# A graph kernel on one core: two decoder layers computed by node halves, and part of the attention moved under them

## The chip, the cores and the metric

The kernel runs on one core of a Trainium2 chip. The metric is the device time of one execution in microseconds. Before the change the median of three runs is 590.27 us (589.01 to 590.64). The execution that the profiler recorded took 589.99 us.

## The reference, cut to what matters

512 nodes with 256 features and 16384 edges with 512 features. A message network of three layers runs over the edges, its outputs are summed per node, and then a decoder of three layers runs over the nodes. The change touches the second and third layer of the decoder, the two norms behind them, and the attention over the eight heads of each node that follows.

```python
m = gelu(h_E @ m0_w + m0_b); m = gelu(m @ m1_w + m1_b); m = gelu(m @ m2_w + m2_b)
dh = segment_sum(m, src_idx, 512) / 30
h = layer_norm(h_V + dh, ln1_g, ln1_b)
d = gelu(h @ d0_w + d0_b)            # 256 -> 1024
d = gelu(d @ d1_w + d1_b)            # 1024 -> 1024
d = d @ d2_w + d2_b                  # 1024 -> 256
x = layernorm(x + layer_norm(h + d, ln2_g, ln2_b))
Q, K, V = x @ Wq, x @ Wk, x @ Wv     # each [512, 8 heads, 32]
score = softmax(einsum('nhd,ngd->nhg', Q, K) / sqrt(32))
x1 = einsum('nhg,ngd->nhd', score, V)
attn_out = segment_sum(x1[dst] * x1[src], dst, 512)
h = layernorm(x + attn_out @ O_w + O_b)
h = layernorm(h + relu(h @ f1_w + f1_b) @ f2_w + f2_b)
# then a GRU cell of h with itself, a residual and a last norm
```

All of it is in float32.

## The kernel before, in words

Every engine has its own program, written out by hand in the order in which it runs; the engines wait for one another on counting semaphores. There is no scheduler. Nodes lie on 128 partitions, so the 512 nodes are four chunks (`NC = 4`) and two halves of two chunks each (`NODE_HALF`). Names: PE is the matrix engine, DVE the vector engine, ACT the scalar engine, POOL the general one, SP the engine that only starts DMAs.

The edge stage takes the first 400 us or so, then come the last sums of the edges and the first norm. The change does not move any compute instruction there.

The first decoder layer (`d0`, L1597) makes 1024 features of the nodes, transposed (features on partitions, nodes along the row), in 8 tiles for each node half. Its results are split in two parts for the next layer: ACT writes the gelu twice, once in full (`d_T`) and once rounded (`d_hi`), and DVE subtracts (`rest_gelu`, L1130) to get the rest (`d_lo`). The weights of the second layer are split the same way, one column block `m` at a time: ACT rounds it (`round_d1w`, L662), DVE takes the rest (`rest_d1w`, L1125). Each product is then three matmuls: high by high, high by rest, rest by high.

The second layer (`d1`, L1635) has 8 output tiles of 128 features by all 512 nodes, each the sum of 8 × 3 matmuls with 512 columns: 192 matmuls. The third (`d2`, L1647) makes rows, 128 nodes by 256 features for each chunk: 4 × 8 × 3 = 96 matmuls with 256 columns. It begins when all eight `d1` tiles have been through the gelu.

Behind it DVE and POOL do two norms in a row for each node half (`sums_and_stats`, `moments`, `between_norms`): DVE has the sums and statistics, POOL the inverse square root (`inverse_std`, L513). The result `xp` is turned by PE (L1586), copied by ACT (L656), and multiplied with the attention weights (`qkv`, L1666). The attention of a chunk is made of DVE instructions over 128 × 2048 elements: the products of q and k (L1229, L1287), their sum over the 32 features of a head, the softmax, the products with v (L1267, L1297), and their sum over the eight heads. For chunks 0 to 2 PE does the sums, as matmuls with the identity matrix as the moving operand (`add_up`, L1676); for chunk 3 DVE does them (L1290, L1298). Then PE gathers the attention results over the edges with matmuls against edge counts (`gather`, L1687), and the rest of the layer follows.

`keep_warm` (L1549) issues matmuls of the identity with itself into a bank nobody reads.

Two groups of DMAs stand around this: the bias and norm rows (`rows`, one row of the input copied to all partitions), and the weights of the later layers. SP starts them in the order of its program, each behind a wait.

## Time and profile before

| what | value |
|---|---|
| median of three runs | 590.27 us |
| the profiled execution | 589.99 us |
| its span, first to last instruction | 587.8 us |
| what lies around the span | 2.19 us |
| PE busy | 98% of the span |
| DVE busy | 79% of the span |
| ACT busy | 63% of the span |
| second decoder layer on PE | 447.1 to 490.5 us |
| third decoder layer on PE | 490.5 to 502.0 us |
| norms and attention up to the last gathers | 502.0 to 539.8 us |
| from the last gathers to the end | 539.8 to 587.8 us |

A timeline row gives the start and the length of an instruction. Instructions of one engine overlap by a little: two DVE instructions that don't depend on one another start about 0.07 us earlier than the length says, and one that waits for the one before it starts about 0.03 us later. PE lengths overlap far more, because matmuls are pipelined; for PE the distance between starts is what counts, and the chain of waits gives it (a row of the chain with its count, divided).

### The profile page before, as it was taken

The numbers are of one execution on the slowest core, as the hardware profiler recorded it, in microseconds if no ns is written. First come the engines' busy times: TensorE is split into PE (matmuls) and PEld (weight loads), VectorE is DVE, ScalarE is ACT, GpSimd is POOL, SyncE is SP. The second block draws the span as 40 slices with busy tenths as digits, with TensorE's granted clock in tenths as the row PEclk, the third lists the DMA queues.
The fourth block names the chain that finished last, engine by engine and source line by source line (L and its number), as shares of the span: only waits on it lengthen the run. The fifth ranks groups of instructions, "written<-read, shape, count | busy, mean of one in ns | idle before, by whom it ended". The sixth has DMA issues, their size and how long they took to land.

```text
span 587.8 us, 8621 instructions
## 1 busy us (share of the span) xinstructions
PE 574.4 (98%) x3043; PEld 487.9 (83%) x3043; DVE 461.8 (79%) x792; ACT 369.2 (63%) x566; POOL 226.1 (38%) x212
## 2 busy tenths in 40 slices
PE   7999999999999999999999999999999999999995
PEld 6788888888888888888888888888888889677863
DVE  4996497778778887788998889879866566898767
ACT  5876786777778767777776678767366344221342
POOL 4065677556666544545544555530000010200101
PEclk9999999999999999999999999999999999999999
DMA  8265487385576627556553875323163304000001
GB/s 292 85 202 195 144 286 220 101 285 172 172 204 209 205 89 248 155 160 209 165 182 117 322 241 176 115 91 84 54 261 134 124 28 144 0 2 0 1 0 37
DMA packets 34505, 86.88 MB, mean 148 GB/s; under 512 B 3872, under 2 KB 23200, under 8 KB 29856
## 3 DMA queue, kind: packets, MB, share of 16 engines
q1 hardware_dynamic: 27264, 67.09, 36.3%
q0 software_dynamic: 6912, 19.10, 8.6%
q8 instruction: 26, 0.43, 0.3%
q10 hardware_dynamic: 288, 0.13, 0.1%
q14 instruction: 15, 0.12, 0.1%
HBM read 66.69 MB, written 19.62 MB: 147 GB/s over the span
## 4 chain that ended last, share of the span: by engine, by line
PE 86%; DVE 8%; ACT 2%; issue 2%; POOL 1%; DMA 1%; POOLq 0%; ACTq 0%
PE ps L1417 28%; PE ps L1477 10%; PE ps L1635 7%; PE ps L1483 5%; PE ps L1459 5%; PE ps L1520 5%; PE ps L1455 5%; PE ps L1454 4%; PE ps L1597 3%; PE ps L1676 2%; PE ps L1522 2%; PE ps L1762 1%; PE ps L1647 1%; PE ps L1666 1%; DVE hi_pack L920 1%
## 5 line engine op out<-in xcount | busy, mean ns | idle before, releaser
L503 POOL DMA_INDIRECT sorted_rows<-m,place x120 | 167.1, 1393 | 150.7 <-ACT m L565 122.7
L548 ACT ACTIVATE m_hi<-ps,cols 128x512 fp32r<-128x512 f32 x128 | 88.6, 692 | 66.7 <-PE ps L1417 40.7
L889 DVE TENSOR_TENSOR m_lo<-m_out,m_hi 128x512 fp32r<-128x512 f32 x128 | 88.4, 692 | 50.6 <-ACT m_out L550 47.8
L1417 PE MATMUL ps<-x_lo,w_hi 128*128 128x512 f32 x244 | 95.4, 391 | 0.0
L1417 PE MATMUL ps<-x_hi,w_hi 128*128 128x512 f32 x244 | 95.4, 391 | 0.0
L1417 PE MATMUL ps<-x_hi,w_lo 128*128 128x512 f32 x244 | 95.1, 390 | 0.0
L550 ACT ACTIVATE m_out<-ps,cols 128x512 f32<-128x512 f32 x128 | 88.5, 691 | 0.0
L763 DVE TENSOR_TENSOR x_lo<-x_raw,x_hi 128x1024 fp32r<-128x1024 f32 x62 | 73.1, 1218 | 5.4 <-ACT x_hi L542 5.4
L1477 PE MATMUL ps<-w_lo,m_hi 128*128 128x256 f32 x256 | 64.2, 283 | 0.0
L1477 PE MATMUL ps<-w_hi,m_hi 128*128 128x256 f32 x256 | 64.0, 282 | 0.0
L565 ACT ACTIVATE m<-m_in 128x512 f32<-128x512 f32 x64 | 39.5, 635 | 38.9 <-DVE m_in L902 38.9
L542 ACT ACTIVATE x_hi<-x_raw 128x1024 fp32r<-128x1024 f32 x62 | 62.3, 1061 | 0.0
L513 POOL TENSOR_TENSOR norm_cols<-norm_cols 128x2 f32<-128x2 f32 (+1 forms) x15 | 11.4, 758 | 117.1 <-DVE norm_cols L1069 117.1
L1417 PEld LDWEIGHTS ps<-x_hi,w_lo 128*128 128x128 f32 x244 | 45.8, 188 | 9.8
L920 DVE TENSOR_SCALAR hi_pack<-iota,sorted_raw 128x256 fp32r<-128x256 f16 x144 | 53.3, 407 | 0.0
L1417 PEld LDWEIGHTS ps<-x_hi,w_hi 128*128 128x128 f32 x244 | 45.9, 188 | 8.8
L902 DVE TENSOR_TENSOR m_in<-ps,m2b 128x512 f32<-128x512 f32 x64 | 41.2, 685 | 15.2 <-PE ps L1483 15.0
L1417 PEld LDWEIGHTS ps<-x_lo,w_hi 128*128 128x128 f32 x244 | 45.9, 188 | 8.4
L1520 PE MATMUL ps<-hi_pack,src_hot 128*128 128x512 f32 x144 | 52.4, 400 | 0.0
L1454 PE MATMUL ps<-m_hi,w_hi 128*128 128x512 f32 x128 | 50.1, 391 | 0.2 <-ACT m_hi L548 0.2
L1455 PE MATMUL ps<-m_hi,w_lo 128*128 128x512 f32 x128 | 50.2, 392 | 0.0
L1477 PEld LDWEIGHTS ps<-w_lo,m_hi 128*128 128x128 f32 x256 | 49.0, 191 | 1.2
(252 smaller groups left out, 1143.0 us busy)
## 6 DMA issues: line engine op xcount, KB each, us to landing
x_raw<-in_edges_dram SPq DMA_DIRECT2D x31, 1024.0 KB, 6.1
sorted_raw<-sorted_rows SPq DMA_DIRECT2D x24, 647.5 KB, 4.5
sorted_raw<-sorted_rows SPq DMA_DIRECT2D x6, 518.0 KB, 4.0
d_w<-in_d_dram SPq DMA_DIRECT2D x3, 1024.0 KB, 8.9
d_w<-in_d_dram SPq DMA_DIRECT2D x1, 3072.0 KB, 9.7
rows<-in_rows_dram SPq DMA_DIRECT2D x1, 2176.0 KB, 8.3
sorted_rows<-m,place POOLq DMA_INDIRECT x120, 4.7
w_raw<-in_w_dram SPq DMA_DIRECT2D x4, 256.0 KB, 5.5
```

The costliest lines, as they stand in the source:

```text
L503: pool.indirect_dma_start(out=sorted_d, out_offset=bass.IndirectOffsetOnAxis(ap=place[:, at:at + 1], axis=0), in_=m2[:, b % 2, t], in_offs ...
L542: nc.scalar.activation(x_hi[:, b % 2, K_HALF[h]], x_raw[:, b % 2, K_HALF[h]], ACT.Copy).then_inc(x_hi_done, 1)
L548: nc.scalar.activation(out_hi[:, m], ps[:, bank], ACT.Gelu, bias=col(bias, m)).then_inc(hi_signal, 1)
L550: nc.scalar.activation(m_out[:, m], ps[:, bank], ACT.Gelu, bias=col(bias, m)).then_inc(signal, 1)
L763: nc.vector.tensor_tensor(x_lo[:, b % 2, ks], x_raw[:, b % 2, ks], x_hi[:, b % 2, ks].bitcast(F32), ALU.subtract).then_inc(x_lo_done, 1)
L889: nc.vector.tensor_tensor(lo[:, m], m_out[:, m], hi[:, m].bitcast(F32), ALU.subtract).then_inc(done, 1)
L920: nc.vector.tensor_scalar(pack_hot[:, q % 2, t], iota[:, 0:2 * P], near, unit, ALU.is_equal, ALU.mult)
L1417: last = nc.tensor.matmul(out, left, right, start=(k == 0 and i == 0), stop=(k == KE - 1 and i == 2))
L1454: nc.tensor.matmul(out, w(1, k, m, w_hi), m0_hi[:, k], start=(k == 0), stop=False, skip_group_check=True)
L1455: nc.tensor.matmul(out, w(1, k, m, w_lo), m0_hi[:, k], start=False, stop=False, skip_group_check=True)
L1477: nc.tensor.matmul(out, m1_hi[:, k, e], part[:, at:at + H], stop=False, skip_group_check=True, start=(k == 0 and part is w_hi and t % 2 == 0))
L1520: nc.tensor.matmul(group_both[:, g], hot, hi_pack[:, q % 2, t], start=False, stop=False, skip_group_check=True)
```

## The change

It does six things.

- The second and third decoder layers run by node halves: second layer of half 0 (all 8 tiles, 256 columns), third layer of half 0, second layer of half 1, third layer of half 1. The rounded weights of all 8 column blocks are now kept (`d1w_hi`, `d1w_lo` with `KD` blocks instead of two), so the second half finds them; blocks are rounded three tiles ahead instead of two.
- PE turns chunks 0 and 1 of the attention input and multiplies them with the attention weights between matmuls of the second layer of half 1. DVE does both chunks' attention there, and now does the sums of these chunks itself instead of PE. Only chunk 2 (`ADDED`) is still summed by PE.
- The two norms are done chunk by chunk, also on POOL.
- The rows of bias and scale are laid out anew, and the nine that are needed first are loaded in front of the third layer's weights; the others and the GRU weights come behind the counts. Their additions move behind the first products of chunk 2 and into the last layers' norms.
- ACT turns the weights for chunk 2 alone between two gelus, and does the exponentials of chunks 0 and 1 in the middle of its gelus.
- `keep_warm` products stand around the turns of chunks 2 and 3, and 14 of them before the last `add_up`.

```diff
-for _name, _n in (("ln1_g", H), ("ln1_b", H), ("d2_b", H), ("ln2_g", H), ("ln2_b", H), ("O_b", H),
-                  ("t_ln1_w", H), ("t_ln1_b", H), ("f2_b", H), ("t_ln2_w", H), ("t_ln2_b", H),
-                  ("b_ih", 3 * H), ("b_hh", 3 * H)):
+for _name, _n in (("b_ih", 3 * H), ("b_hh", 3 * H), ("t_ln2_w", H), ("t_ln2_b", H),
+                  ("ln1_g", H), ("ln1_b", H), ("d2_b", H), ("ln2_g", H), ("ln2_b", H), ("O_b", H),
...
-        SCORE_BANK, OUT_BANK = (2, 6, 2), (3, 1, 0)
+        SCORE_BANK, OUT_BANK = 3, 0
+        ADDED = 2
         D0_BANK = (0, 1, 6, 7)
-        D1_BANK = (4, 5, 2, 3)
+        D1_BANK = (3, 4, 5)
...
             sp.dma_start(d1_w[:, D1_FIRST:].rearrange("p a b -> p (a b)"), d1_d[:, D1_FIRST * D:]).then_inc(d1_loaded, 16)
-            for dst, src in ((w_ih, wih_d), (w_hh, whh_d)):
-                sp.dma_start(dst[:].rearrange("p a b -> p (a b)"), src).then_inc(gru_loaded, 16)
+            sp.dma_start(rows[:, LATE_ROWS:], rows_d[:, LATE_ROWS:].to_broadcast([P, NROWS - LATE_ROWS])).then_inc(rows_loaded, 16)
             sp.wait_ge(d0_done, 2 * KD)
             sp.dma_start(d2_w, d2_d.rearrange("p (a b) -> p a b", b=H)).then_inc(d2_loaded, 16)
             sp.wait_ge(count_step, 1 + 4 * COUNTS)
-            sp.dma_start(rows[:], rows_d.to_broadcast([P, NROWS])).then_inc(rows_loaded, 16)
+            sp.dma_start(rows[:, 0:LATE_ROWS], rows_d[:, 0:LATE_ROWS].to_broadcast([P, LATE_ROWS])).then_inc(late_rows_loaded, 16)
+            for dst, src in ((w_ih, wih_d), (w_hh, whh_d)):
+                sp.dma_start(dst[:].rearrange("p a b -> p (a b)"), src).then_inc(gru_loaded, 16)
             sp.wait_ge(d1_done, KD)
             for dst, src in ((wqk, wqk_d), (wv, wv_d)):
                 sp.dma_start(dst[:].rearrange("p a b -> p (a b)"), src).then_inc(qkv_loaded, 16)
+            sp.wait_ge(d1_done, 2 * KD)
...
+                first, second = NODE_HALF[half]
+                for c in (first, first, second, second):
+                    inverse_std([c])
...
+            def gelu_1_out(half, m):
+
+                i = 2 * KD + half * KD + m
+                act.wait_ge(d1_done, half * KD + m + 1)
+                if half and m == 0:
+                    act.wait_ge(d2_done, 2)
+                gelu_split_out(i, d1_bank(half, m), col("d1_b", m), d1_hi[:, m])
+
+            round_d1w(2)
             for m in range(KD):
-                act.wait_ge(d1_done, m + 1)
-                gelu_split_out(2 * KD + m, ps[:, D1_BANK[m % 4]], col("d1_b", m), d1_hi[:, m])
-                if m + 2 < KD:
-                    round_d1w(m + 2)
-                if m in (3, 4):
+                gelu_1_out(0, m)
+                if m + 3 < KD:
...
+            gelu_1_out(1, 0)
+            chunk_columns(0)
+            qkv(0)
+            gelu_1_out(1, 1)
+            chunk_columns(1)
+            qkv(1)
+            gelu_1_out(1, 2)
+            gelu_1_out(1, 3)
+            exponential(0, 2, 1)
+            gelu_1_out(1, 4)
+            gelu_1_out(1, 5)
             nc.scalar.activation(wqk_turned[:].rearrange("p k (t d h) -> p (k t) d h", t=2, h=HEADS),
...
+            gelu_1_out(1, 6)
+            gelu_1_out(1, 7)
             nc.scalar.activation(top[:, 0:1], cols[:, 0:1], ACT.Exp, scale=0.0)
...
+            rows_after(1, "ln1_g", None, bias_row(0), hats[0])
+            sum_and_stats(0)
+            first = norms[0]
+            ln2_bias(1)
+            between_norms(0, first)
+            sum_and_stats(1)
+            attention_in(0, first + 1)
+            rest_gelu_1(1, 0)
+            between_norms(1, first + 2)
+            attention_in(1, first + 3)
+            summed_scores(0)
+            rest_gelu_1(1, 1)
+            summed_scores(1)
+            less_top(0, 2)
+            rest_gelu_1(1, 2)
+            rest_gelu_1(1, 3)
+            softmax(0, 2, 1)
+            make_out_terms(0)
+            rest_gelu_1(1, 4)
+            sum_out_terms(0)
+            dve.wait_ge(x1_ready, 1)
+            make_out_terms(1)
+            rest_gelu_1(1, 5)
+            rest_gelu_1(1, 6)
+            sum_out_terms(1)
+            rest_gelu_1(1, 7)
+
+            sum_and_stats(2)
+            first = norms[0]
+            link(nc.vector.tensor_scalar(two_ones[0:33], ident[0:33], 0.0, None, ALU.mult))
+            for at in (0, 32):
+                nc.vector.tensor_scalar(two_ones[at:at + 1], ident[at:at + 1], 0.0, 1.0, ALU.mult, ALU.add).then_inc(b_split, 1)
+            between_norms(2, first)
+            sum_and_stats(3)
+            attention_in(2, first + 1)
+            between_norms(3, first + 2)
...
+            def layer_d1(half, between):
+
+                for m in range(KD):
+                    n = half * KD + m
+                    if n >= 3:
+                        pe.wait_ge(gelu_out, 2 * KD + n - 2)
+                    if half == 0:
+                        pe.wait_ge(d1w_split, m + 1)
+                    cols_m = slice(m * P, (m + 1) * P)
+                    for k in range(KD):
+                        if m == 0:
+                            pe.wait_ge(gelu_split, half * KD + k + 1)
+                        ops = passes(d1w_hi[:, k, cols_m], d1w_lo[:, k, cols_m], d0_hi[half][:, k], d0_lo[half][:, k])
+                        for i, (a, b) in enumerate(ops):
+                            last = nc.tensor.matmul(d1_bank(half, m), a, b, start=(k == 0 and i == 0), stop=(k == KD - 1 and i == 2),
+                                                    skip_group_check=True)
+                        if k < KD - 1 and (m, k) in between:
+                            between[m, k]()
+                    last.then_inc(d1_done, 1)
+
+            def layer_d2(half):
+
+                pe.wait_ge(d2w_split, 2)
+                for c in NODE_HALF[half]:
+                    for k in range(KD):
+                        if c == NODE_HALF[half][0]:
+                            pe.wait_ge(gelu_split, 2 * KD + half * KD + k + 1)
+                        e = slice((c % 2) * P, (c % 2 + 1) * P)
+                        ops = passes(d1_hi[:, k, e], d1_lo[:, k, e], d2w_hi[:, k], d2w_lo[:, k])
+                        for i, (a, b) in enumerate(ops):
+                            last = nc.tensor.matmul(d2_rows(c), a, b, start=(k == 0 and i == 0),
+                                                    stop=(k == KD - 1 and i == 2), skip_group_check=True)
+                    last.then_inc(d2_done, 1)
+
+            layer_d1(0, {})
+            layer_d2(0)
+            layer_d1(1, {(1, 2): lambda: turn_chunk(0), (1, 5): lambda: qkv(0),
+                         (2, 0): lambda: turn_chunk(1), (2, 4): lambda: qkv(1)})
+            layer_d2(1)
+            keep_warm(4, 4)
+            turn_chunk(2)
+            keep_warm(2, 4)
+            qkv(2)
+            turn_chunk(3)
+            keep_warm(2, 4)
+            qkv(3)
+
+            def add_up(c, bank, ready):
+
+                pe.wait_ge(prod_ready, ready)
+                for j in range(HEADS):
                     last = nc.tensor.matmul(ps[:, bank, 0:H], ident[:], prod[c][:, j * H:(j + 1) * H],
-                                            start=(j == 0), stop=(j == parts - 1))
+                                            start=(j == 0), stop=(j == HEADS - 1))
```

What stands on PE directly behind the third layer before: the warm products, the turns, and the attention weights of the first chunk (`xp` is the attention's input, `act_T` its turned copy, `wqk_turned` the weights of q and k).

```order
L1647 MATMUL ps<-d2w_hi,d_lo 128x256
L1549 MATMUL ps<-ident 128x128 x4
L1586 MATMUL ps<-ident,xp 128x128 [waits hat_ready]
L1586 MATMUL ps<-ident,xp 128x128
L1586 MATMUL ps<-ident,xp 128x128 [waits hat_ready]
L1586 MATMUL ps<-ident,xp 128x128
L1666 MATMUL ps<-wqk_turned,act_T 128x512 [waits act_ready,wqk_ready,qkv_loaded]
L1666 MATMUL ps<-wqk_turned,act_T 128x512 [waits act_ready]
L1666 MATMUL ps<-wv,act_T 128x256 [waits act_ready] x2
```

After the change the first of these multiplications stands on PE inside the second tile of the second layer of half 1 (`d1w_hi` are its weights, `d_hi` the nodes' features).

```order
L1749 MATMUL ps<-d_hi,d1w_hi 128x256
L1749 MATMUL ps<-d_lo,d1w_hi 128x256
L1749 MATMUL ps<-d_hi,d1w_lo 128x256
L1731 MATMUL ps<-wqk,act_T 128x512 [waits act_ready,wv_ready,qkv_loaded]
L1731 MATMUL ps<-wqk,act_T 128x512 [waits act_ready]
L1731 MATMUL ps<-wv_turned,act_T 128x256 [waits act_ready] x2
L1749 MATMUL ps<-d_hi,d1w_hi 128x256
L1749 MATMUL ps<-d_lo,d1w_hi 128x256
L1749 MATMUL ps<-d_hi,d1w_lo 128x256
L1749 MATMUL ps<-d_hi,d1w_hi 128x256
```

So the turn and four matmuls of chunk 0 have moved in front of some 150 matmuls of the second layer and the whole of the third layer's second half.

DVE has the attention of the first chunks behind the second norm before (`prod` are products over 128 × 2048 elements, `qk_rows` is q and k).

```order
L1229 TENSOR_TENSOR prod<-qk_rows 128x1024 [waits qkv_out]
L1080 TENSOR_SCALAR xp<-res,mean_var,norm_cols 128x256 [waits rstd_ready]
L1080 TENSOR_SCALAR xp<-res,mean_var,norm_cols 128x256
L1229 TENSOR_TENSOR prod<-qk_rows 128x1024 [waits qkv_out]
L1229 TENSOR_TENSOR prod<-qk_rows 128x2048 [waits qkv_out]
L1235 TENSOR_REDUCE probs<-ps 128x64 [waits prod_summed]
L1251 TENSOR_REDUCE top<-probs 128x8 [waits dve_step]
L1252 TENSOR_TENSOR probs<-probs,top 128x64 [waits dve_step]
L1259 TENSOR_REDUCE total<-probs 128x8 [waits exp_done]
L1260 RECIPROCAL total<-total 128x8 [waits dve_step]
```

After the change it has them between the differences that the second layer's second half needs (`d_lo<-d_T,d_hi`; `hat` now holds q and k of chunks 0 and 1, `d_w` the products).

```order
L1261 TENSOR_TENSOR d_w<-hat 128x2048 [waits qkv_out]
L1262 TENSOR_REDUCE probs<-d_w 128x64 [waits dve_step]
L1178 TENSOR_TENSOR d_lo<-d_T,d_hi 128x256 [waits gelu_out,dve_step]
L1261 TENSOR_TENSOR d_w<-hat 128x2048 [waits qkv_out]
L1262 TENSOR_REDUCE probs<-d_w 128x64 [waits dve_step]
L1275 TENSOR_REDUCE top<-probs 128x16 [waits dve_step]
L1276 TENSOR_TENSOR probs<-probs,top 128x128 [waits dve_step]
L1178 TENSOR_TENSOR d_lo<-d_T,d_hi 128x256 [waits gelu_out] x2
L1283 TENSOR_REDUCE total<-probs 128x16 [waits exp_done]
L1284 RECIPROCAL total<-total 128x16 [waits dve_step]
L1285 TENSOR_TENSOR probs<-probs,total 128x128 [waits dve_step]
```

The sums over features are a DVE instruction now (L1262), and the two chunks share one softmax.

The third place is PE around the last sum. Before, the gathers of chunks 0 and 1 (L1687) stand directly in front of it (L1676), and three other sums in front of those; here are the last rows:

```order
L1687 MATMUL ps<-x,count 128x256 [waits x1_out]
L1687 MATMUL ps<-x,count 128x256
L1687 MATMUL ps<-x,count 128x256 [waits x1_out]
L1687 MATMUL ps<-x,count 128x256
L1676 MATMUL ps<-prod,ident 128x256 [waits prod_ready]
L1676 MATMUL ps<-prod,ident 128x256 x7
L1687 MATMUL ps<-x,count 128x256 [waits x1_out]
L1687 MATMUL ps<-x,count 128x256
L1687 MATMUL ps<-x,count 128x256 [waits x1_ready]
```

After, only the sum of chunk 2's scores is left in front of the gathers of chunks 0 and 1 (L1797), and warm products (L1626) stand behind these:

```order
L1626 MATMUL ps<-ident 128x128 x14
L1786 MATMUL ps<-prod_late,ident 128x256 [waits prod_ready]
L1786 MATMUL ps<-prod_late,ident 128x256 x7
L1797 MATMUL ps<-x,count 128x256 [waits x1_out]
L1797 MATMUL ps<-x,count 128x256
L1797 MATMUL ps<-x,count 128x256 [waits x1_ready]
L1797 MATMUL ps<-x,count 128x256
L1797 MATMUL ps<-x,count 128x256 [waits x1_out]
L1797 MATMUL ps<-x,count 128x256
```

Of the six sums that PE did before (44 matmuls of L1676) two are left (16 matmuls of L1786), and 14 warm products stand directly ahead of the last one.

## Rows read from the trace of the kernel before

**Rows 1.** The page: the chain that ended last, by engine.
```profile
PE 86%; DVE 8%; ACT 2%; issue 2%; POOL 1%; DMA 1%; POOLq 0%; ACTq 0%
```

**Rows 2.** Busy us by stretch: PE, PEld, DVE, ACT, POOL; clock; DMA; GB/s.
```profile
447.10:490.50 43.40, 43.40 (x193) 35.90 (x192) 27.37 (x36) 18.14 (x27) 2.50 (x2) 1.00 0.21 76
...
490.50:502.00 11.50, 11.50 (x97) 11.48 (x96) 7.14 (x22) 5.45 (x6) 0.94 (x2) 1.00 0.54 184
...
502.00:539.80 37.80, 35.99 (x154) 27.22 (x152) 34.00 (x50) 8.05 (x20) 2.73 (x3) 1.00 0.00 1
```

**Rows 3.** The chain that ended last, 447 to 555: start us, us, what.
```profile
447.12 43.56 PE ps L1635 x192
...
490.68 5.77 PE ps L1647 x48
...
518.20 5.16 PE ps L1666 x16
...
531.36 0.30 DVE top L1251
...
533.28 2.30 DVE prod L1267
...
535.63 3.73 PE ps L1676 x16
...
539.39 0.39 ACT x L715
...
539.82 2.86 PE ps L1687 x12
...
554.66 0.44 PE ps L1586 x4
```

**Rows 4.** Timeline of PE: start us, us, instruction, count.
```profile
502.03 1.05 PE L1549 MATMUL ps<-ident 128*128 128x128 f32 x8
...
504.27 1.95 PE L1666 MATMUL ps<-wqk_turned,act_T 128*128 128x512 f32 x4 [0.57 <-ACT act_T L656]
```

**Rows 5.** Timeline of ACT, 440 to 508.
```profile
440.25 0.47 ACT L668 ACTIVATE d_T<-ps,cols 128x256 f32<-128x256 f32 x1
...
503.75 0.66 ACT L656 ACTIVATE act_T<-ps 128x256 f32<-128x256 f32 x2 [5.52 <-PE ps L1586]
...
504.42 1.28 ACT L718 ACT_TABLE_LOAD   x1
...
505.72 0.20 ACT L718 ACTIVATE top<-cols 128x1 f32<-128x1 f32 x1
...
507.13 0.60 ACT L698 ACTIVATE qk_rows<-ps 128x512 f32<-128x512 f32 x1 [1.21 <-PE ps L1666]
```

**Rows 6.** Timeline of DVE, 499 to 548.
```profile
499.65 0.48 DVE L1200 SCALAR_TENSOR_TENSOR res<-res,norm_cols,x_rows 128x256 f32<-128x256 f32 x1
...
521.70 2.28 DVE L1229 TENSOR_TENSOR prod<-qk_rows 128x2048 f32<-128x2048 f32 x1
...
529.04 2.29 DVE L1290 TENSOR_REDUCE probs<-f_T 128x64 f32<-128x2048 f32 x1
...
545.43 0.43 DVE L1314 BATCH_NORM_STATS2 stats<-res 128x6 f32<-128x256 f32 x1
...
547.30 0.15 DVE L1069 TENSOR_SCALAR norm_cols<-mean_var 128x1 f32<-128x1 f32 x1
...
548.22 0.41 DVE L1080 TENSOR_SCALAR hat<-res,mean_var,norm_cols 128x256 f32<-128x256 f32 x1 [0.45 <-POOL norm_cols L513]
```

**Rows 7.** DMA issues: tensor, count, KB, us from issue to landing.
```profile
w_hh<-in_whh_dram SPq DMA_DIRECT2D x1, 768.0 KB, 12.6
...
wv<-in_wv_dram SPq DMA_DIRECT2D x1, 256.0 KB, 4.0
```

**Rows 8.** PE before its clock was up, and after.
```profile
7.45 1.05 PE L1434 MATMUL ps<-x_hi,w_lo 128*128 128x512 f32 x2
...
11.06 0.62 PE L1434 MATMUL ps<-x_hi,w_lo 128*128 128x512 f32 x2
```

More of the change, by code:

```diff
@@ L36 @@
 KD = D // P
+NH = N // 2
 NC = N // P
@@ L667, in gelu_split_out, with chunk_columns @@
                     act.wait_ge(gelu_split, i - 3)
-                nc.scalar.activation(d_T[:, i % 4, 0:hi.shape[-1]], out, ACT.Gelu, bias=bias)
+                nc.scalar.activation(d_T[:, i % 4], out, ACT.Gelu, bias=bias)
                 nc.scalar.activation(hi, out, ACT.Gelu, bias=bias).then_inc(gelu_out, 1)
+            def chunk_columns(c):
+                turned[0] += 1
+                act.wait_ge(hat_turned, turned[0])
+                at = (c % 2) * P
+                for k in range(KH):
+                    nc.scalar.activation(act_T[:, k, c * P:(c + 1) * P], turned_bank(c // 2, k)[:, at:at + P],
+                                         ACT.Copy).then_inc(act_ready, 1)
             act.wait_ge(early_loaded, 48)
@@ L691, in _ @@
                     nc.scalar.activation(d2w_hi[:, ks], d2_w[:, ks], ACT.Copy).then_inc(d2w_hi_done, 1)
-            act.wait_ge(bias_sums, 5)
-            for out, at in ((b_hi_lo[0:33, 0:3 * H], span("b_ih")), (b_hi_lo[0:33, 3 * H:], (span("b_hh")[0] + 2 * H, span("b_hh")[1]))):
-                nc.scalar.activation(out, rows[0:33, slice(*at)], ACT.Copy).then_inc(b_hi_done, 1)
             def qkv(c):
-                act.wait_ge(qkv_done, c + 1)
-                nc.scalar.activation(qk_rows[:, c], ps[:, c % 2], ACT.Copy).then_inc(qkv_out, 1)
-                nc.scalar.activation(v_rows[:, c], ps[:, 4 + c % 2, 0:H], ACT.Copy).then_inc(qkv_out, 1)
@@ L1269, in _ @@
-            dve.wait_ge(d2_done, NC)
-            variance(NODE_HALF[1])
-            score_products(0, slice(0, DH // 2))
-            dve.wait_ge(rstd_ready, norms[0])
-            hats_written(1, lambda c: normed(res, xp, c))
-            score_products(0, slice(DH // 2, DH))
-            score_products(1)
-            for c in range(2):
-                scores(c, c + 1)
-                less_top(c, c + 1)
-                softmax(c, c + 1, c + 1)
-                if c == 0:
-                    made = step(out_products(0))
@@ new lines, in _ @@
+            dve.wait_ge(late_rows_loaded, 16)
+            ih, hh = (rows[0:33, at:at + 2 * H] for at in (span("b_ih")[0], span("b_hh")[0]))
+            nc.vector.tensor_tensor(ih, ih, hh, ALU.add).then_inc(gate_bias_sum, 1)
+            summed_scores(NC - 1)
+            dve.wait_ge(prod_summed, 1)
+            part_sums = ps[:, SCORE_BANK, 0:H].rearrange("p (d r) -> p r d", d=4)
+            link(nc.vector.tensor_reduce(probs[:, ADDED].rearrange("p h g -> p (h g)"), part_sums, AX_X, ALU.add))
@@ L1300, in _ @@
+            sum_out_terms(NC - 1)
             dve.wait_ge(hat_ready, hats[0])
@@ L1651, in _, with turn_chunk @@
-            keep_warm(4, 0)
-            turned = [turn_rows(xp, 0), None]
-            pe.wait_ge(qkv_loaded, 32)
-            pe.wait_ge(wqk_ready, 1)
+            def turn_chunk(c):
+                hats[0] += 1
+                pe.wait_ge(hat_ready, hats[0])
+                at = (c % 2) * P
+                for k in range(KH):
+                    last = nc.tensor.transpose(turned_bank(c // 2, k)[:, at:at + P], xp[:, c, k * P:(k + 1) * P], ident[:])
+                last.then_inc(hat_turned, 1)
+                acts[0] += KH
+                turned_at[c] = acts[0]
@@ L1664, in qkv @@
                     for k in range(KH):
-                        pe.wait_ge(act_ready, turned[c // 2] - KH + k + 1)
-                        last = nc.tensor.matmul(ps[:, bank, 0:width], act_T[:, k, c * P:(c + 1) * P], weights[:, k],
-                                                start=(k == 0), stop=(k == KH - 1))
-                last.then_inc(qkv_done, 1)
-            def add_up(c, bank, ready, counts, parts=HEADS):
-                for j in range(parts):
-                    if j * len(counts) % parts == 0:
-                        pe.wait_ge(ready, counts[j * len(counts) // parts])
+                        pe.wait_ge(act_ready, turned_at[c] - KH + k + 1)
@@ new lines, in qkv @@
+                        last = nc.tensor.matmul(out, act_T[:, k, c * P:(c + 1) * P], weights[:, k], start=(k == 0),
+                                                stop=(k == KH - 1))
+                    last.then_inc(qkv_done, 1)
+            def layer_d1(half, between):
[3 more added lines that the diff above has]
+                        pe.wait_ge(gelu_out, 2 * KD + n - 2)
+                    if half == 0:
+                        pe.wait_ge(d1w_split, m + 1)
+                    cols_m = slice(m * P, (m + 1) * P)
+                    for k in range(KD):
[8 more added lines that the diff above has]
+                    last.then_inc(d1_done, 1)
```

379 lines of the change are left out of this document (180 added, 199 removed).

## The prediction

> **What bounds the kernel now.** I read the share of each engine in the chain of waits first: PE 86%, DVE 8% [rows 1]. Then busy time by stretch: in the second and third decoder layer (447.1 to 502.0) PE never stops, while DVE works 27.4 of 43.4 us and 7.1 of 11.5; behind them, from 502.0 to 539.8, PE is busy 36.0 and DVE 34.0 of 37.8 us [rows 2]. So two engines are full in the attention, and DVE is half free just before it. Then the chain in order of time, for what follows what [rows 3], and the timelines for single lengths [rows 4 to 6]. The mark for everything below is 539.82, the start of the last gathers [rows 3]. What follows it stays the same work, so the span moves by as much as this mark.
>
> **The change, step by step.** Lengths of DVE and ACT below are start to start: a row's length less 0.07 us where the next instruction doesn't depend on it, plus 0.03 where it does.
>
> 1. Second layer by halves. Before: 43.56 us for 192 matmuls of 512 columns, 0.227 each. The third layer has 256 columns: 5.77 us for 48, 0.120 each [rows 3]. The new second layer has 384 of those: 384 × 0.120 = 46.1, **+2.5 us**. From below: half of 0.227 is 0.1135, +0. I take 0.120, as the row has the same shape and also a new stationary block each time. The third layer stays at 11.5.
>
> 2. Weights rounded ahead. A tile now takes 24 × 0.120 = 2.88 us, and beside it ACT has two gelus (0.47 each [rows 5], 0.83 until the second is out) and one rounding of about 1 us, DVE the difference (0.35), the weights' rest (about 1.15) and a count (about 1.1): 2.6 of 2.88. It fits. The last split of the third layer's weights ends about 470.4 where PE asks at 470.0: **+0.4 us**.
>
> 3. Turns and q, k, v of chunks 0 and 1 between the matmuls. A chunk's turn is half of 0.44, its q, k, v half of 5.16 [rows 3]: 2 × (0.22 + 2.58) = **5.6 us** longer on PE. Second layer of half 1: 447.0 + 46.1 + 5.8 (third layer, half 0) + 0.4 + 5.6 = ends at **504.8**.
> Do its inputs come in time? Third layer, chunk 0, is out at 473.3. DVE needs sum and statistics 1.2, the wait for POOL 0.9 (a `norm_cols` at 547.30, the user at 548.22 [rows 6]), between the norms 1.75 (two instructions of 0.48, statistics 0.43 [rows 6] and 0.3), then chunk 1's sums, and writes `xp` of chunk 0 at 478.9; PE asks at 480.1. Chunk 1: 483.5 against 485.1. The attention weights' DMA starts behind the eighth tile at 470.0 and takes 4.0 [rows 7]; the GRU weights ahead of it landed 12.6 us after issue behind 3 MB of others [rows 7] and now start near 462. ACT asks near 475, PE at 481.4. No stall.
>
> 4. Attention of chunks 0 and 1 on DVE. A product over 2048 takes 2.28, a sum over 2048 takes 2.29 [rows 6], linked 2.32. Chunk 0's q and k are copied (0.60 [rows 5]) at 484.0: product and sum to 488.6, a difference, wait for chunk 1's q and k at 489.3, to 494.0, top 0.6, two differences to 495.2. Exp: table load 1.28, back to gelu 1.28 [rows 5]; the first starts with no wait behind the gelu of tile 3, so exp is there at 495.9. Softmax 0.9; then products, a difference, sum, products (504.2), two differences, sum (507.1), last difference **507.5**. PE asks for it 7 × 0.36 behind 504.8, at 507.3: **+0.2 us**. Third layer of half 1 ends at 510.8 (chunk 2 at 507.9), which is 8.8 us later than the 502.0 of before. So DVE has no slack here: each us that it is late from here on costs one.
> In the trace of before, the table load ends at 505.70 and its function starts at 505.72, and the load itself starts 0.01 us behind the activation before it [rows 5]: a switch costs 1.3 us. The Trainium skill (ScalarE: Activation LUTs, What ACT_TABLE_LOAD costs) gives 1283 ns plus a drain of about 1380 ns for each switch; by that rule exp would come 1.4 us later, and the end with it. The trace agrees with the first number and shows none of the second.
>
> 5. What stays exposed. Chunk 2: out 508.1, sum and statistics 509.3, POOL 510.1, between 511.85; chunk 3's sums 513.05, `xp` of 2 at 513.5, chunk 3 between the norms to 515.6, `xp` of 3 at 516.9. PE turns chunk 2 at 513.7, ACT copies 0.7, q and k 1.72 and copy: 516.85. Products of chunk 2: 516.9 to 519.1, bias 0.6. Chunk 3: turned 517.15, q and k 519.6, copied 520.4; product and sum 525.1; sums of chunk 2 from PE 0.4; from the top to the first products 1.92 (531.36 to 533.28 [rows 3]): 527.4; products of chunk 2: **529.7**. Two products and a sum more: chunk 3's result at 534.2.
> PE: sum of scores 520.4 to 523.9, four gathers of 0.86 to 527.3, 14 warm products. Four cost 1.05 us at most [rows 4], so 14 take 3.1 to 3.2: 530.5. They outlast the products that the sum waits for by 0.8 us. The last sum then starts at 530.5 instead of 535.63, and sum, copy and handover take 4.19 (535.63 to 539.82 [rows 3]): **534.7**.
>
> The mark moves from 539.8 to 534.7: **−5.1 us**. Before, 49.3 us lay between the end of the second layer and the mark; now, from 504.8, 29.9. That is 19.4 us less, against 14.3 us by which the second layer ends later (490.5 to 504.8). Behind the mark the moved pieces (bias rest 0.9, GRU weights 2 × 0.7) go into DVE waits of 1.2 us or more for the last layers' matmuls, and are cost at nothing; without that cover they cost 2.3 us. The rows' DMA and POOL's single norms have no one who waits.
>
> Profiled execution 589.99 − 5.1 = 584.9; it stood 0.28 under the median of 590.27, so **585.2 us**.
>
> **The rivals.**
> *A: DVE is the bound under the layers.* Step 4 has 31 us of DVE work with 0.2 us of slack at its end, and nothing measured interleaving it. For it: every late copy of q, k or v adds one to one, and a switch of tables that holds exp up by 1.4 us would be one such delay (586.6 by itself; I give it 0.05 of the chance of A). Against it: all lengths are from rows of the same shapes. Losing 1.5 to 3 us: 586.7 to 588.2.
> *B: PE loses its clock in the gaps (slower).* Now PE idles at most 0.57 us there [rows 4]. After, it has some 1.8 us without work ahead of chunk 2's turn, and short ones behind it. At the start of the trace a pair of 512-column matmuls lasts 1.05 us at 7.45 and 0.62 at 11.06 [rows 8], 0.42 and 0.23 from start to start: 1.2 against 2.4 GHz. If PE falls to 1.2 GHz at 512 and stays until the scores' sum, q and k of chunk 3 come 5.3 us later and the sum outlasts DVE by 3.3 more: −5.1 + 8.6 = +3.5, so 593.8. It decides from the point where the low clock lasts until chunk 3's q and k are copied, which alone eats the gain. Against it: PE works most of this stretch, and 8 warm products stand in it.
> The Trainium skill (TensorE: Matmul & The Clock Gate, HAM oscillation) says that idle gaps put the array back to half its clock; the idles that I reckon here are short, so I keep this a rival only.
> *C: the attention isn't hidden, as its inputs come late.* `xp` of chunk 0 has 1.2 us, the attention weights' DMA some 5. If PE waits 4 us at the first turn, the end is 4 us later: 589.2, no change. Against it: the sums of step 3.
>
> **How the numbers follow.** Forecast (583.5 to 586.5) 0.60, A 0.20, B 0.07, C 0.05, and 0.08 for a larger gain: 0.1135 us for each matmul of step 1 would give 582.7. The range 582.6 to 588.5 leaves out B, C and a piece of A. This kernel's runs can tell 0.3%, 1.8 us. Faster by more than that (under 588.5): 0.88. Same (to 592.0): 0.06. Slower: 0.06.
>
> **What would show it.** Second-layer matmuls 0.120 us apart; PE without a gap until 504.8, then one under 0.5 us in the third layer's first chunk; DVE nearly full from 484 to 507; table loads of 1.28; the last sum starting right behind the warm products near 530.5; the mark at 534.7. I am wrong if PE waits in the second layer of half 1, if identity sums or q, k, v take double their length behind 511, or if DVE waits for weights.

## The result, and the profile after

The changed kernel takes 583.81 us in the median of four runs (583.55 to 585.65), beside 589.65 us (589.01 to 590.64, four runs) for the kernel before: a ratio of 0.9907, with a 95% interval of 0.9887 to 0.9927. Forecast were 585.2 us. The profiled execution took 583.78 us; its span is 581.9 us, 5.9 less than the 587.8 of before. Measured a second time, in a later set of six runs, the same kernel has a median of 585.91 us (583.12 to 586.18). Why its executions fall into two groups is the main thing that the experiments below are about.

Busy us by stretch, with the columns of [rows 2], for the three stretches that now correspond: both halves of the second layer and the first half of the third, the second half of the third, and what follows up to the last gathers.

```profile
446.50:503.60 57.10, 56.78 (x453) 54.46 (x452) 49.69 (x76) 30.73 (x56) 2.69 (x4) 1.00 0.21 79
503.60:509.90 6.30, 6.00 (x51) 5.80 (x49) 5.31 (x13) 2.33 (x4) 0.59 (x1) 1.00 0.60 209
509.90:533.90 24.00, 21.74 (x114) 17.46 (x112) 21.05 (x29) 4.48 (x12) 1.74 (x3) 1.00 0.00 0
```

Before, DVE was busy 27.4 of 43.4 us and 7.1 of 11.5 us in the two layers [rows 2]; now it is busy 49.7 of 57.1 and 5.3 of 6.3. The stretch behind the layers has shrunk from 37.8 to 24.0 us. The layers themselves have grown from 54.9 to 63.4 us, by 8.5.

The chain that ended last (start us, us, what), to be laid beside [rows 3]:

```profile
446.56 19.81 PE ps L1749 x168
...
468.21 1.24 DVE d2w_lo L1228
...
469.50 6.02 PE ps L1765 x48
...
480.70 2.58 PE ps L1731 x8
...
486.00 2.58 PE ps L1731 x8
...
506.12 0.42 DVE d_lo L1178
...
506.59 0.63 PE ps L1765 x3
...
533.92 2.86 PE ps L1797 x12
```

The mark, the start of the last gathers, is at 533.92 instead of 539.82. The second layer starts at 446.56 instead of 447.12, which is no effect of the change: over the traces of kernels that share this edge stage that start lies anywhere from 445.96 to 447.50. From the start of the second layer to the mark it is 87.36 us now and 92.70 before, so 5.3 us of the 5.9 belong to the change and 0.56 to the scatter of that start. From the mark to the end it is 48.0 us in both. The bias additions and the GRU weights' DMAs that moved there cost nothing.

DVE under the layers (timeline: start us, us, instruction, count, idle before and what ended it):

```profile
483.09 2.29 DVE L1261 TENSOR_TENSOR d_w<-hat 128x2048 f32<-128x2048 f32 x1 [0.54 <-ACT hat L737]
...
488.38 2.29 DVE L1261 TENSOR_TENSOR d_w<-hat 128x2048 f32<-128x2048 f32 x1 [0.23 <-ACT hat L737]
...
503.93 2.28 DVE L1300 TENSOR_REDUCE x<-d_w 128x256 f32<-128x2048 f32 x1
506.12 0.41 DVE L1178 TENSOR_TENSOR d_lo<-d_T,d_hi 128x256 fp32r<-128x256 f32 x1
507.25 0.42 DVE L1236 TENSOR_TENSOR res<-ps,skip 128x256 f32<-128x256 f32 x1 [0.71 <-PE ps L1765]
...
526.79 2.29 DVE L1359 TENSOR_TENSOR prod_late<-probs,v_late 128x2048 f32<-128x2048 f32 x1
```

Eight instructions of 2.28 or 2.29 us stand between 483.1 and 506.2, between the differences that PE needs. ACT's switch to the exponential and back:

```profile
493.36 1.28 ACT L743 ACT_TABLE_LOAD   x1
494.66 0.31 ACT L743 ACTIVATE probs<-probs 128x128 f32<-128x128 f32 x1
494.99 1.28 ACT L690 ACT_TABLE_LOAD   x1
496.28 0.48 ACT L690 ACTIVATE d_T<-ps,cols 128x256 f32<-128x256 f32 x1
```

And PE behind the layers:

```profile
509.92 1.05 PE L1626 MATMUL ps<-ident 128*128 128x128 f32 x8
512.70 0.44 PE L1710 MATMUL ps<-ident,xp 128*128 128x128 f32 x2 [1.73 <-DVE xp L1125]
...
513.60 1.96 PE L1731 MATMUL ps<-wqk_turned,act_T 128*128 128x512 f32 x4
...
526.71 3.29 PE L1626 MATMUL ps<-ident 128*128 128x128 f32 x28
529.83 3.62 PE L1786 MATMUL ps<-prod_late,ident 128*128 128x256 f32 x16
```

Three things matter here: PE is without work for 1.73 us ahead of the turn of chunk 2; the multiplications with q's and k's weights behind it take 1.96 us in this execution; and the last sum starts right behind the 14 warm products (28 entries), 0.75 us after the products of chunk 2 that it needs (526.79 + 2.29 = 529.08).

### The profile page after: what moved, and what is told of

Read it like the earlier page. It is cut to its first block, busy times and chain, and to the rows that moved or that the text cites. A ratio compares the mean times of both kernels' runs of the same rounds, so it can differ in the third digit from the quotient of the medians.

```text
span 581.9 us, 9019 instructions
## 1 busy us (share of the span) xinstructions
PE 567.1 (97%) x3215; PEld 490.2 (84%) x3215; DVE 471.7 (81%) x801; ACT 375.4 (64%) x585; POOL 226.4 (39%) x216
## 4 chain that ended last, share of the span: by engine, by line
PE 85%; DVE 8%; ACT 3%; issue 2%; DMA 2%; POOL 0%; POOLq 0%; SPq 0%; ACTq 0%
PE ps L1494 28%; PE ps L1554 10%; PE ps L1749 5%; PE ps L1560 5%; PE ps L1536 5%; PE ps L1597 5%; PE ps L1532 5%; PE ps L1531 5%; PE ps L1674 3%; PE ps L1599 2%; PE ps L1731 2%; PE ps L1797 1%; PE ps L1786 1%; PE ps L1865 1%; PE ps L1765 1%
## 5 line engine op out<-in xcount | busy, mean ns | idle before, releaser
L535 POOL TENSOR_TENSOR norm_cols<-norm_cols 128x1 f32<-128x1 f32 (+1 forms) x19 | 12.7, 670 | 140.6 <-DVE norm_cols L1114 140.6
```

## The experiments

Each kernel below is the changed one with the edit shown. Every median stands beside runs of the kernel before on the same chip, whose medians were 589.58, 589.61 and 589.47 us in the three sets. Traces are compared from the start of the second layer, since that start varies.

### The attention of chunks 0 and 1 behind the layers

```diff
-            layer_d1(1, {(1, 2): lambda: turn_chunk(0), (1, 5): lambda: qkv(0),
-                         (2, 0): lambda: turn_chunk(1), (2, 4): lambda: qkv(1)})
+            layer_d1(1, {})
             layer_d2(1)
-            keep_warm(4, 4)
+            turn_chunk(0)
+            keep_warm(2, 4)
+            qkv(0)
+            turn_chunk(1)
...
+            keep_warm(60, 4)
```

ACT and DVE are reordered to match: DVE takes the two chunks behind the second norm of chunk 3.

> The changed kernel (layers by halves, chunk by chunk norms, the sums of chunks 0 and 1 on DVE), but the turns, q, k and v of chunks 0 and 1 on PE and their attention on DVE stand behind the third layer of half 1; PE has 60 warm products there. Theory (the gain is DVE's attention under the layers): the second layer ends 5.6 us earlier (498.0), xp of chunk 3 is there at 509.9 instead of 516.0, then eight DVE instructions of 2.32 us, 0.6 and 1.3 for the softmax follow until 530.5, and the rest as now until the last gathers: mark at 547 to 548 instead of 533.9, time 597, 1.3% slower than the kernel before. Rival (the gain comes from the norms by chunks and from fewer sums on PE): not slower than the kernel before, 588 to 590.

Measured: 598.41 us (597.18 to 598.62), ratio 1.0145 (1.0127 to 1.0162). DVE's timeline, one row of PE's, and the end of the chain:

```profile
509.52 2.28 DVE L1257 TENSOR_TENSOR d_w<-hat 128x2048 f32<-128x2048 f32 x1
...
527.76 2.29 DVE L1296 TENSOR_REDUCE x<-d_w 128x256 f32<-128x2048 f32 x1
530.08 2.29 DVE L1338 TENSOR_TENSOR prod_late<-qk_late 128x2048 f32<-128x2048 f32 x1
...
532.43 5.41 PE L1783 MATMUL ps<-prod_late,ident 128*128 128x256 f32 x16 [2.18 <-DVE prod_late L1338]
...
548.34 2.86 PE ps L1794 x12
```

The block of two chunks lies bare for 20.5 us (509.52 to 530.05), and the mark moves to 548.34. So the gain comes from where DVE's attention stands, and the rival (norms by chunks, fewer sums on PE) is out: with both of these in place the kernel is 8.8 us slower than the one before. Some 1.8 us of that is not DVE's block but PE's clock: PE idles 2.18 us ahead of the sum of chunk 2's scores, and this sum, which is in the chain, takes 5.41 us instead of 3.62. The run doesn't show what the halves cost alone, as DVE still does the sums here that PE did before; no version leaves them on PE. The norms by chunks and the moved rows have no run of their own either.

### Weights rounded two tiles ahead

```diff
-            round_d1w(2)
             for m in range(KD):
                 gelu_1_out(0, m)
-                if m + 3 < KD:
-                    round_d1w(m + 3)
+                if m + 2 < KD:
+                    round_d1w(m + 2)
```

DVE's half of the splitting (`rest_d1w`) is moved likewise.

> The changed kernel, but the second layer's weights are rounded two tiles ahead again instead of three. Theory: a tile of half the nodes takes PE only 2.83 us, and from the end of a tile to the finished rest of the block two tiles on there are 3.27 us (gelu from 452.26, rounding to 454.05, rest to 455.31 behind a tile end at 452.06), so PE waits about 0.5 us at every other tile of the first half: +1.4 us in all (at most 6 x 0.5 = 2.9), and PE gaps in front of the tiles in the trace. Rival: the extra distance was not needed, the difference is within 0.3 us and PE has no gap.

Measured: 586.72 us (585.70 to 586.89), ratio 0.9946 (0.9932 to 0.9961). The chain:

```profile
445.96 2.85 PE ps L1747 x24
...
450.65 1.24 DVE d1w_lo L1172
...
451.94 3.11 PE ps L1747 x24
...
456.89 1.24 DVE d1w_lo L1172
...
458.26 3.08 PE ps L1747 x24
...
470.77 1.33 PE ps L1763 x9
```

PE now waits for a block's split at every second tile. From the second layer's start to the third layer it takes 24.81 us, against 22.94 (446.56 to 469.50) with three tiles ahead: 1.9 us, where 1.4 were expected. The median lies 2.9 us over that of the changed kernel's first measurement. The rest is the matter of the clock below: in this kernel's profile PE idles 1.73 us ahead of chunk 2's turn, q and k of chunk 2 take 3.29 us instead of 1.96, and the mark stands 90.92 us behind the second layer's start instead of 87.36, which is 1.9 + 1.7.

### DVE's last difference ahead of the last sum

```diff
-            sum_out_terms(1)
             rest_gelu_1(1, 7)
+            sum_out_terms(1)
```

> The changed kernel with the last difference of the second layer (the one that PE waits 0.4 us for) ahead of the last sum of chunk 1 on DVE. Theory A (the wait costs its length): PE's gap in the third layer goes and the end comes 0.4 us earlier, span 581.5. Theory B (DVE is the bound there, not PE): the gap goes, but DVE now waits for the gelu before its sum and reaches chunk 2's sum at the same time as before, 507.25 to 507.3; the span does not move beyond 0.1 us, apart from what the stretch before it varies.

Measured: 585.16 us (583.99 to 585.97), ratio 0.9922 (0.9903 to 0.9942). Timelines of DVE and PE:

```profile
504.70 0.42 DVE L1178 TENSOR_TENSOR d_lo<-d_T,d_hi 128x256 fp32r<-128x256 f32 x1 [0.68 <-ACT d_hi L691]
505.04 2.28 DVE L1300 TENSOR_REDUCE x<-d_w 128x256 f32<-128x2048 f32 x1
507.24 0.42 DVE L1236 TENSOR_TENSOR res<-ps,skip 128x256 f32<-128x256 f32 x1
...
512.69 0.44 PE L1710 MATMUL ps<-ident,xp 128*128 128x128 f32 x2 [2.25 <-DVE xp L1125]
...
513.58 3.53 PE L1731 MATMUL ps<-wqk_turned,act_T 128*128 128x512 f32 x4
```

PE's wait in the third layer goes, and the layer ends at 509.38 instead of 509.92. But DVE takes up chunk 2's rows at 507.24, as before (507.25). In the changed kernel DVE idles 0.71 us just ahead of that, until PE has finished these rows, and PE had waited for DVE's difference. Here DVE idles 0.68 us earlier, for ACT's gelu, and the sum of 2.28 us that now stands behind the difference lasts until chunk 2's rows are taken up. So this order gains nothing, as theory B said: it moves DVE's idle time and takes none away. It doesn't show that PE's wait is free in every order; the changed kernel's chain runs through it (DVE `d_lo` at 506.12, PE at 506.59, DVE at 507.25). The half microsecond that PE gains only makes its next gap longer, and in this execution q and k of chunk 2 took 3.53 us instead of 1.96. The mark stands 88.89 us behind the second layer's start, 1.5 us later than in the changed kernel.

### Fewer warm products, or none

Three kernels: ten warm products instead of 14 ahead of the last sum; none there; none behind the third layer at all.

```diff
-            keep_warm(14, 1)
+            keep_warm(10, 1)
```

> The changed kernel with 10 warm products instead of 14 ahead of the last sum. Theory: in the changed kernel the products of chunk 2 are there at 529.08 and PE begins the last sum at 529.83, behind the warm products; with four of 0.22 us less it begins when the products come, 529.1, and everything behind it is 0.7 to 0.8 us earlier: span 581.2. Rival: something else holds the gathers (chunk 3's result at 533.61 is there 0.3 us before they start), then only 0.3 us are gained: 581.6.

> The changed kernel without the 14 warm products ahead of the last sum. Theory (the gap needs no filling): PE is idle for 2.2 us, the matmuls behind keep their distance of 0.216 us, and the last sum begins at 529.1: span 581.2, as with 10. Rival (the clock falls in the gap): the 16 parts of the last sum come 0.43 us apart instead of 0.216, the sum lasts 3.5 us longer, the span is 584.6 or more.

```diff
-            keep_warm(4, 4)
...
-            keep_warm(2, 4)
...
-            keep_warm(2, 4)
...
-            keep_warm(14, 1)
```

> The changed kernel without any warm products behind the third layer (4, 2, 2 and 14). Theory: PE now idles some 2.7 us ahead of chunk 2's turn, 0.7 before its q and k, 0.7 before chunk 3's, and 2.2 before the last sum, and keeps its clock: span 581.2, as without the 14 alone. Rival (PE falls to 1.2 GHz at the longest idle): q and k of chunks 2 and 3 take 3.4 us each instead of 1.7, the scores' sum 6.9 instead of 3.45: 5 to 9 us more, span 587 to 591.

Measured: 584.39 us (582.87 to 585.67, six runs), 584.90 us (584.56 to 587.20, five runs) and 587.21 us (584.65 to 587.59, four runs). PE of the first, with ten:

```profile
526.99 2.39 PE L1626 MATMUL ps<-ident 128*128 128x128 f32 x20
529.42 3.72 PE L1786 MATMUL ps<-prod_late,ident 128*128 128x256 f32 x16
```

PE of the second, without the 14:

```profile
514.23 3.42 PE L1731 MATMUL ps<-wqk_turned,act_T 128*128 128x512 f32 x4
...
531.47 5.41 PE L1786 MATMUL ps<-prod_late,ident 128*128 128x256 f32 x16 [2.27 <-DVE prod_late L1359]
```

PE of the third, without any:

```profile
512.45 0.69 PE L1710 MATMUL ps<-ident,xp 128*128 128x128 f32 x2 [2.63 <-DVE xp L1125]
513.60 3.75 PE L1731 MATMUL ps<-wqk_turned,act_T 128*128 128x512 f32 x4 [0.46 <-ACT act_T L699]
```

With ten products the last sum starts 82.56 us behind the second layer's start instead of 83.27, and the mark comes 86.75 behind it instead of 87.36: 0.6 us. The sum starts right behind both now: the warm products end at 529.4 and DVE's products of chunk 2 too (527.1, 2.29 us long). Without the 14, PE stands for 2.27 us, the granted clock between 530 and 535 is 0.66 in the mean, and the same sum of 16 entries takes 5.41 us instead of 3.62. The 14 products thus outlast DVE by 0.75 us and save 1.8. That the balance is about 1.1 us shows in two traces that both lost the clock at chunk 2: without the 14 the mark stands 90.16 us behind the second layer's start, with them 89.07 (the changed kernel's second profile, below). In the kernel without any, chunk 2's q and k and the last sum are slow (3.75 and 5.41 us), but chunk 3's q and k (1.96) and the sum of the scores (3.62) are not, where its expectation's rival had all of them slow. I had taken the clock for safe in these gaps; these two runs show that it isn't.

The six runs with ten products have spans of 581.1, 581.3 and 581.6 us at a mean clock of 0.997 to 0.999, and of 583.5, 583.8 and 583.9 us at 0.996. The changed kernel's first four have 581.7, 581.9 and 582.0, and one of 583.8 us, again at 0.996.

### The gap ahead of chunk 2's turn filled

```diff
-            keep_warm(4, 4)
+            keep_warm(11, 4)
```

The second kernel has this edit and ten warm products ahead of the last sum.

> The changed kernel with 11 warm products instead of 4 between the third layer and chunk 2's turn. Theory (the clock falls by chance in this gap): the changed kernel's executions lie in two groups, spans of 581.7 to 582.0 at a mean clock of 0.997 to 0.999 and 583.8 at 0.996, and where a trace shows the second kind, q and k of chunk 2 take 3.3 us instead of 1.8 on PE. With the idle of 1.7 us cut to 0.2 no execution has the second kind: all spans within 0.6 us of 581.7, and the median is 583.5 us. Rival (the two groups come from elsewhere, the edge stage or the DMAs): the second group stays, with spans near 583.8 in a quarter to a half of the executions. The third layer's end and chunk 2's xp don't move by either.

> The changed kernel with 11 warm products ahead of chunk 2's turn instead of 4, and 10 ahead of the last sum instead of 14. Theory: as with the first gap filled, and the last sum starts 0.6 us earlier, when its products come: spans near 581.0, median 582.9 us, the best of all. Rival: the shorter row of warm products lets the clock fall ahead of the last sum, which then lasts 5.4 us instead of 3.5, in some executions: spans of 583.

Measured: 583.44 us (583.01 to 583.97) and 583.61 us (582.92 to 583.95), four runs each. PE of the first:

```profile
510.11 2.62 PE L1626 MATMUL ps<-ident 128*128 128x128 f32 x22
512.89 0.44 PE L1710 MATMUL ps<-ident,xp 128*128 128x128 f32 x2 [0.17 <-DVE xp L1125]
...
513.79 1.96 PE L1731 MATMUL ps<-wqk_turned,act_T 128*128 128x512 f32 x4
```

The idle time ahead of the turn is 0.17 us, nothing is later for it (the mark stands 87.35 us behind the second layer's start, against 87.36), and the eight spans of both kernels are 581.1 to 582.1 us. In the second kernel's trace the mark comes 0.6 us earlier, at 86.76, and its last sum keeps its 3.72 us; but its median did not fall to the 582.9 us that I expected, and isn't below the first's.

### The changed kernel and the filled one once more, side by side

> The changed kernel once more, on the chip of the two runs beside it. Theory (the clock falls in some executions in the 1.7 us without work ahead of chunk 2's turn): the executions fall into two groups again, spans near 581.7 at a mean clock of 0.997 or more, and near 583.8 at 0.996 or less, about one in four in the second; median 583.8. Rival (the one long span of the first measurement was chance of another kind): all spans within 581.2 to 582.3.

> The kernel with 11 warm products ahead of chunk 2's turn and 10 ahead of the last sum, once more. Theory: the second group stays away, all spans between 580.9 and 582.2, median 583.4, spread of the times under 1.2 us. Rival (filling the gap has nothing to do with it, four executions without a long one were luck): one in four at 583.8 here too.

Measured: 585.91 us (583.12 to 586.18) for the changed kernel and 583.26 us (582.69 to 585.58) for the filled one, six runs each. The profiled execution of the changed kernel was of the longer kind, span 584.2 us. Its PE and DVE:

```profile
513.29 0.44 PE L1710 MATMUL ps<-ident,xp 128*128 128x128 f32 x2 [1.74 <-DVE xp L1125]
...
514.18 3.22 PE L1731 MATMUL ps<-wqk_turned,act_T 128*128 128x512 f32 x4
517.20 1.50 PE L1731 MATMUL ps<-wv,act_T 128*128 128x256 f32 x4
...
518.07 2.29 DVE L1345 TENSOR_TENSOR prod_late<-qk_late 128x2048 f32<-128x2048 f32 x1 [1.45 <-ACT qk_late L737]
...
519.43 2.82 PE ps L1731 x8
...
536.21 2.86 PE ps L1797 x12
```

This is the same program as in the section on the result, and up to the turn of chunk 2 it runs alike: 66.15 us from the second layer's start, 66.14 there. Then q and k take 3.22 us instead of 1.96 and v 1.50 instead of 1.03 (1.2 instead of 2.4 GHz for most of it; the mean granted clock is 0.69 from 515 to 520). DVE, which waited 0.18 us for that copy, waits 1.45. By chunk 3 the clock is back (2.82 us for all eight entries in either execution), and the mark stands 89.07 us behind the second layer's start instead of 87.36: 1.7 us. The same gap of 1.73 or 1.74 us stands in three more traces above: with ten warm products q and k kept their 1.96 us, with two tiles ahead they took 3.29 and without the 14 products 3.42.

Of the ten executions of the changed kernel five have a mean clock of 0.996 and spans of 583.8 to 584.3 us, the other five 0.997 or more and 581.3 to 582.0. In the mean the two kinds are 2.4 us apart, of which the trace gives 1.7 to this gap; another 0.6 us between the two traces lies ahead of the second layer's start, and whether that goes with the kind isn't shown. Of the 18 executions of the three versions with the gap filled (the third is in the next section) none is at or below 0.996. One of them, in the repeat here, is still long: 583.8 us at a clock of 0.999. It has no trace, and what made it long stays open; so the expectation that all six would be under 582.2 did not hold (the profiled one had 582.3 too), and neither did that of one long execution in four for the changed kernel, which had four in six.

### The third layer's weights rounded earlier

```diff
-                if m in (5, 6):
+                for j in range(2 if m == 5 else 0):
                     act.wait_ge(d2_loaded, 16)
-                    ks = slice((m - 5) * 4, (m - 5) * 4 + 4)
+                    ks = slice(j * 4, j * 4 + 4)
```

This stands on top of the 11 and 10 warm products.

> As the kernel with 11 and 10 warm products, and ACT rounds both halves of the third layer's weights behind tile 5 instead of behind tiles 5 and 6, so that DVE's last split (468.21, 1.23 us long) starts when the difference before it ends, some 0.5 us earlier, and the wait of about 0.3 us ahead of the third layer goes. Theory: the third layer of half 0 starts 22.65 us after the second layer's start (22.94 in the changed kernel), everything behind it 0.3 us earlier, median 583.1 to 583.3. Rival (two roundings behind one tile, 0.83 + 1.06 + 1.06 = 2.95 us of ACT in a tile of 2.83, make ACT late for tile 6 and DVE with it): no gain, PE starts the third layer at 22.9 or later.

Measured: 582.64 us (582.13 to 583.15), ratio 0.9884 (0.9870 to 0.9899); the changed kernel on the same chip had 0.9925 (0.9906 to 0.9944). The chain:

```profile
446.86 22.62 PE ps L1749 x192
469.48 5.76 PE ps L1765 x48
```

All 192 matmuls of the first half are one piece now, and the third layer follows without a wait. In the chain a row of PE lasts to the end of its last matmul, which the next one overlaps; on the timeline the third layer's first matmul starts at 469.32, 22.46 us behind the second layer's start instead of 22.94, and its second follows 0.12 us later instead of 0.22. So the wait had cost 0.58 us and not the 0.3 that I expected to get back. The mark stands 86.21 us behind the start, against 86.76 in both traces of the kernel with 11 and 10 warm products: 0.55 us. This is the lowest median measured: it beats both kernels, the changed one by 3.3 us side by side. Most of these 3.3 us is the clock: the shorter executions of the changed kernel had spans of 581.3 and 581.7 us there, against 580.3 to 581.3 here. Against the kernel with 11 and 10 (583.26 us, 0.9885 to 0.9917) the intervals overlap, and the gain of the earlier rounding is shown by the traces alone.

## Why the prediction came out as it did

**Second layer by halves, +2.5 us.** The mechanism is right, the term is 0.8 us too large: 19.81 us for 168 matmuls are 0.118 each, not 0.120, so 384 take 45.3 us and not 46.1. The duration came from the third layer's row, which is 2% above what this run of matmuls does. It is not the 0.1135 of the rival of a larger gain either.

**Rounding ahead, and +0.4 us for the last split.** It fits within a tile, and rounding three tiles ahead instead of two is worth the 1.9 us of the experiment. The wait for the last split cost 0.58 us (0.48 until its end and 0.10 on the next matmul), and the last version takes it away at no cost.

**Turns and q, k, v between the matmuls, +5.6 us.** Measured 2 × (0.22 + 2.58). PE never waited for an input there: `xp` of chunk 0 was written at 478.4 and PE took it at 479.25, a slack of 0.8 us where 1.2 were forecast. Rival C is out. The second layer ended at 503.6 for 504.8; 0.4 us of that is the start, 0.8 us the working.

**DVE's 31 us under the layers, +0.2 us.** Its last difference was done at 506.5 for 507.5, but PE asked for it at 506.1 for 507.3, so the wait was 0.46 us, and 0.10 on the next matmul. An order of DVE's work that took the wait away gained nothing, because DVE then idled 0.68 us for ACT where it had idled 0.71 for PE; whether another order would save the half microsecond isn't shown. Rival A, DVE as a bound that costs 1.5 to 3 us, did not come about. Matmuls (+1.7), turns, q, k and v (+5.6) and the two waits (+0.6 each) make up the 8.5 us by which the layers have grown.

ACT's exponential starts 0.02 us after the first table load ends, and the second load 0.02 us after the exponential, so this part of rival A fell as well; by the drain of about 1380 ns that the Trainium skill (ScalarE: Activation LUTs, What ACT_TABLE_LOAD costs) gives beside the load for every switch, the exponential would have started near 496.0 and not at 494.66. The measurement decides.

**The exposed end.** `xp` of chunk 3 was written at 515.6 for 516.9, chunk 2's products ended at 529.1 for 529.7, the last sum started at 529.8 for 530.5, the mark is 533.9 for 534.7. From the end of the third layer to the mark it is 24.0 us, forecast 23.9.

**The sum.** −5.1 us forecast; −5.3 measured from the second layer's start, and −5.9 by the spans. That these agree to 0.2 us is partly luck, since the matmuls' term was 0.8 us too large and the two waits together 0.5 us too small. The forecast of 585.2 us lies between the changed kernel's two kinds of executions, and that hides the step that failed: **rival B**. I gave it 7%, wrote that the idles are short and kept it a rival only, and priced it as all or nothing: a low clock from 512 to the sum of the scores, 593.8 us. In five of ten executions (by their span and mean clock; one of them has a trace, and two traces of kernels that differ elsewhere show the same at the same gap) PE did lose its clock at that very gap, which was 1.73 us long for the 1.8 forecast. But it lost it only for chunk 2's q, k and v, and the price was 1.7 us in the trace, where I had put 8.6. The sign of being wrong that I had named, q, k and v at double their length behind 511, came for q and k of this chunk (3.22 us for 1.96), and in no more. The point that I named, whether the low clock lasts until chunk 3's q and k, is what decided: it did not. The Trainium skill (TensorE: Matmul & The Clock Gate, HAM oscillation) says that idle gaps put the array back to half its clock. The traces agree for this gap in three of five, and for the last one, where after 2.27 us of idling the sum took 5.41 us instead of 3.62. I had entered the 14 warm products as 0.8 us of cost only, and should have entered the 1.8 us that they save beside it.

## What to carry to other kernels

When one engine is full and the other half free in one stage, and both are full in the next, splitting the first stage by rows of its output lets the second stage's work start under it; what it costs here is 4% on the split layer's matmuls, and the gain depends on the second engine's pieces fitting between the first one's needs. Look at each gap on PE that the new order leaves, also at one as short as the 1.73 us here, and fill it up to the point where the result that ends it arrives: here seven more 128-column products left one long execution in 18, where there had been five in ten, at no cost in the trace. And compare such versions by many executions, side by side: four executions of the changed kernel showed one of the longer kind, six others four.

## What the runs showed of the hardware

PE's clock can fall after an idle time of 1.7 us, and not in every execution: the same program with the same gap (1.73 and 1.74 us) ran the next four 512-column entries in 1.96 us once and in 3.22 us once, at a mean granted clock of 1.00 and 0.69 from 515 to 520. Over all five traces with this gap they took 1.96 us twice and 3.22, 3.29 and 3.42 us in the others. After 2.25 and 2.63 us of idling they took 3.53 and 3.75 us, and after 0.16 to 0.18 us 1.95 or 1.96 in four traces. Three sums of 16 entries behind 2.18 and 2.27 us of idling took 5.41 us each, where those behind work took 3.62 or 3.72. In every trace that had lost the clock at chunk 2 it was back for chunk 3's q and k, which took 1.96 us.

An fp32r matmul of 256 columns with a new stationary block each time came 0.118 us after the one before it, against 0.227 for one of 512 columns [rows 3]: the same work in pieces of half the columns costs 4% more.
